# One dense head fewer, and one gathered head more, in the last block of an eight-block tower

## What was changed

The number of dense heads by block.

`DHS` gives the dense heads of each block: four in blocks 0 to 6, three in block 7. Block 7 then has 96 dense chunks instead of 128, and 5 x 4 = 20 items instead of 16, of which 8 still lie in body 6. Its 12 others are spread over the first 0.75 of body 7 (8 over the first 0.5 before). The attention of block 6 fills the first 0.75 of that body, and that of block 7 starts at 0.75 (0.51 before). Pair 1, still the late one, now holds a dense and a gathered head. In the top-k of block 7, one head's stair is left out, and the selection of gathered heads is done in couples of two, two and one. For all blocks, the store of the three bf16 parts of the dense scores goes out as three DMAs instead of one. Buffers of the gathered heads are sized for five.

```diff
-DH = 4
-GH = H - DH
+DHS = [4, 4, 4, 4, 4, 4, 4, 3]
+DMAX, GMAX = max(DHS), H - min(DHS)
...
-LEAD = 8
+LEAD = [8, 8, 8, 8, 8, 8, 8, 8]
+LEAD_AT = 0.5
+LAST_TO = 0.75
...
-LAST_BACK_AT = 0.51
+LAST_BACK_AT = 0.75
...
+def couples(b):
+    return [(h, min(2, H - h)) for h in range(DHS[b], H, 2)]
...
-PARTS[NB - 1, 0], PARTS[NB - 1, 1] = [2, 3, 0], [1]
+LATE = (DHS[NB - 1] - 1) // 2
+PARTS[NB - 1, 0], PARTS[NB - 1, 1] = [p for p in (2, 3, 0, 1) if p != LATE], [LATE]
...
-        line += even(("dense",), CHUNKS, 0.0, 1.0, 0)
+        line += even(("dense",), DHS[c] * NCHUNK, 0.0, 1.0, 0)
...
-    if 0 <= c < NB:
-        line += even(("gather",), BEATS * (ITEMS - LEAD), 0.0, 1.0 - LEAD / ITEMS, 1)
-    if 0 <= c + 1 < NB:
-        line += even(("gather",), BEATS * LEAD, 1.0 - LEAD / ITEMS, 1.0, 1)
+    here = ITEM0[c + 1] - ITEM0[c] - LEAD[c] if 0 <= c < NB else 0
+    ahead = LEAD[c + 1] if 0 <= c + 1 < NB else 0
+    turn = here / (here + ahead) if 0 <= c < NB - 1 else 1.0 - LEAD_AT if c < 0 else LAST_TO
+    if here:
+        line += even(("gather",), BEATS * here, 0.0, turn, 1)
+    if ahead:
+        line += even(("gather",), BEATS * ahead, turn, 1.0, 1)
...
-                    sp.dma_start(split[b % 2, 0:3, :, :, here].rearrange("s h p n -> p (s h) n"),
-                                 stage[:, 0:3, :, :].rearrange("p s h n -> p (s h) n")).then_inc(parts_out, 16)
+                    for r in range(3):
+                        sp.dma_start(split[b % 2, r, 0:dh, :, here].rearrange("h p n -> p h n"), stage[:, r, 0:dh, :]).then_inc(parts_out, 16)
...
-                if p < DH // 2:
-                    sp.wait_ge(dkv_out, 32 * (b * DH + 2 * p + 2))
-                else:
+                if 2 * p < DHS[b]:
+                    sp.wait_ge(dkv_out, 32 * min(HEAD0[b] + 2 * p + 2, HEAD0[b + 1]))
+                if 2 * p + 1 >= DHS[b]:
                     for r in range(OUTS):
-                        sp.wait_ge(kvo_out[r], 16 * (ITEMS // OUTS) * (b + 1))
+                        sp.wait_ge(kvo_out[r], 16 * len(range(r, ITEM0[b + 1], OUTS)))
```

More of the change, by code:

```diff
@@ L28 @@
 NCHUNK = NK * NK // P
-CHUNKS = DH * NCHUNK
-ITEMS = NT * GH
+HEADS = [(b, hd) for b in range(len(DHS)) for hd in range(DHS[b])]
+HEAD0 = [sum(DHS[:b]) for b in range(len(DHS) + 1)]
+CHUNKS = len(HEADS) * NCHUNK
+ITEM0 = [NT * sum(H - dh for dh in DHS[:b]) for b in range(len(DHS) + 1)]
 GROUP = 4
@@ L42, with top_stages, stair_at @@
 TOP_TO = 0.93
-LAST_BACK_AT = 0.51
+LAST_BACK_AT = 0.75
 BEATS = 6
-TOP = ["max_a", "max_b", "at_a", "at_b", "logs", "drop_a", "drop_b", "next_a", "next_b", "nat_a", "nat_b", "cast", "cand", "candi",
-       "cmax", "cat", "cdrop", "cnext", "clast", "worth", "hots0", "hots1", "hots2", "hots3", "eq0", "idx0", "eq1", "idx1", "wgt"]
-STAIR_AT = {"hots1": 0, "hots2": 1, "hots3": 2, "eq0": 3}
+def couples(b):
+    return [(h, min(2, H - h)) for h in range(DHS[b], H, 2)]
+def top_stages(b):
+    return (["max_a", "max_b", "at_a", "at_b", "logs", "drop_a", "drop_b", "next_a", "next_b", "nat_a", "nat_b", "cast", "cand", "candi",
+             "cmax", "cat", "cdrop", "cnext", "clast", "worth"] + [f"hots{hd}" for hd in range(DHS[b])]
+            + [f"{name}{k}" for k in range(len(couples(b))) for name in ("eq", "idx")] + ["wgt"])
+TOP = [top_stages(b) for b in range(len(DHS))]
+LOG_AT = {"drop_b": range(0, 4), "next_a": range(4, DMAX)}
+def stair_at(b):
+    after = TOP[b].index("hots0") + 1
+    return {TOP[b][after + hd]: hd for hd in range(DHS[b])}
 SLOT_STAGES = 4
@@ L102, in stage_uses @@
     elif key[0] == "top":
[L103 to L107, removed]
+        names = TOP[key[1]]
+        t, k = divmod(k, len(names))
+        if names[k] in LOG_AT and LOG_AT[names[k]].start < DHS[key[1]]:
+            yield key + (t, "log", LOG_AT[names[k]].start), "X"
+        if names[k] in stair_at(key[1]):
+            yield key + (t, "stair", stair_at(key[1])[names[k]]), "X"
     elif key[0] == "dense":
         n = k
-        if n < NB * CHUNKS:
+        if n < CHUNKS:
             yield ("L", n), "L"
@@ L131, in body_order @@
     if 0 <= c + 1 < NB:
-        line += even(("top", c + 1), NT * len(TOP), 0.0, TOP_TO, 4)
+        line += even(("top", c + 1), NT * len(TOP[c + 1]), 0.0, TOP_TO, 4)
     if 0 <= c - 1 < NB - 1:
@@ L265, in tower @@
         key_at = sb("key_at", [P, NK, TOPK], BF16)
-        best16 = sb("best16", [P, 2, DH, TOPK], BF16)
-        worth = sb("worth", [P, DH, 2, TOPK], BF16)
+        best16 = sb("best16", [P, 2, DMAX, TOPK], BF16)
+        worth = sb("worth", [P, DMAX, 2, TOPK], BF16)
         fsum = sb("fsum", [P, 2, H])
-        picked = sb("picked", [P, DH, NC])
+        picked = sb("picked", [P, DMAX, NC])
         ident16 = sb("ident16", [P, P], BF16)
         spread = sb("spread", [P, 4, P], BF16)
-        logs = sb("logs", [P, DH, 2, NK])
-        rest = sb("rest", [P, DH, P])
+        logs = sb("logs", [P, DMAX, 2, NK])
+        rest = sb("rest", [P, DMAX, P])
         hots = [sb(f"hots{i}", [P, 2 * NK, TOPK], BF16) for i in range(HOTS)]
-        stage = sb("stage", [P, 4, DH, P], BF16)
+        stage = sb("stage", [P, 4, DMAX, P], BF16)
         tile = sb("tile", [P, TILES, T], BF16)
@@ L283, in tower @@
         block_rows = sb("block_rows", [P, RING, GROUP, 2 * D])
-        inv = [sb(f"inv{i}", [P, NT, DH]) for i in range(2)]
-        idx = [sb(f"idx{i}", [P, NT, GH * TOPK], U32) for i in range(2)]
-        wgt = [sb(f"wgt{i}", [P, NT, GH * TOPK]) for i in range(2)]
+        inv = [sb(f"inv{i}", [P, NT, DMAX]) for i in range(2)]
+        idx = [sb(f"idx{i}", [P, NT, GMAX * TOPK], U32) for i in range(2)]
+        wgt = [sb(f"wgt{i}", [P, NT, GMAX * TOPK]) for i in range(2)]
         rows = sb("rows", [P, SLOTS, TOPK, 2 * D])
@@ L291, in tower @@
         kept = nc.dram_tensor("kept", (NB, P, NT, H // 2, 2, 2, D), F32, kind="Internal").ap()
-        split = nc.dram_tensor("split", (2, 4, DH, P, T), BF16, kind="Internal").ap()
+        split = nc.dram_tensor("split", (2, 4, DMAX, P, T), BF16, kind="Internal").ap()
         names = ["X0", "X1", "L0", "L1", "L2", "S0", "S1"]
@@ L340, in item @@
         def item(G):
-            b, g = divmod(G, ITEMS)
-            t, h = divmod(g, GH)
+            b = max(k for k in range(NB) if ITEM0[k] <= G)
+            t, h = divmod(G - ITEM0[b], H - DHS[b])
             return b, t, h
@@ L370, in top @@
                 for t in range(NT):
-                    s, k, here = Steps(TOP), b * NT + t, slice(t * P, (t + 1) * P)
+                    s, k, here, dh = Steps(TOP[b]), b * NT + t, slice(t * P, (t + 1) * P), DHS[b]
                     yield from s.to("cat")
                     sp.wait_ge(parts_ready, k + 1)
-                    sp.dma_start(split[b % 2, 0:3, :, :, here].rearrange("s h p n -> p (s h) n"),
-                                 stage[:, 0:3, :, :].rearrange("p s h n -> p (s h) n")).then_inc(parts_out, 16)
+                    for r in range(3):
+                        sp.dma_start(split[b % 2, r, 0:dh, :, here].rearrange("h p n -> p h n"), stage[:, r, 0:dh, :]).then_inc(parts_out, 16)
                     yield from s.to("idx0")
-                    at.wait_free(sp, "top", b, t, "stair", DH - 1)
-                    sp.dma_start(split[b % 2, 3, :, :, here].rearrange("h p n -> p h n"), stage[:, 3, :, :]).then_inc(stairs_out, 16)
+                    at.wait_free(sp, "top", b, t, "stair", dh - 1)
+                    sp.dma_start(split[b % 2, 3, 0:dh, :, here].rearrange("h p n -> p h n"), stage[:, 3, 0:dh, :]).then_inc(stairs_out, 16)
                     yield from s.end()
             def load_tile(u):
-                b, hd, q = u // (CHUNKS // 2), u % (CHUNKS // 2) // (NCHUNK // 2), u % (NCHUNK // 2)
-                if u % (CHUNKS // 2) == 0:
-                    sp.wait_ge(parts_out, 16 * NT * (b + 1))
+                head, q = divmod(u, NCHUNK // 2)
+                b, hd = HEADS[head]
+                if hd == 0 and q == 0:
+                    sp.wait_ge(parts_out, 48 * NT * (b + 1))
                     sp.wait_ge(stairs_out, 16 * NT * (b + 1))
@@ L422, in load_rows @@
                     sp.wait_ge(block_used, (k - RING + 1) * GROUP)
-                row = k * GROUP * P % (DH * NK * NK)
+                row = HEADS[k * GROUP // NCHUNK][1] * NK * NK + k * GROUP % NCHUNK * P
                 sp.dma_start(block_rows[:, k % RING, :, :],
@@ L431, in dense @@
                     load_tile(u)
-                for n in range(NB * CHUNKS + 4):
-                    if n % 2 == 0 and n // 2 + AHEAD < NB * CHUNKS // 2:
+                for n in range(CHUNKS + 4):
+                    if n % 2 == 0 and n // 2 + AHEAD < CHUNKS // 2:
                         load_tile(n // 2 + AHEAD)
                     k = (n + 2) // GROUP
-                    if (n + 2) % GROUP == 0 and RING <= k < NB * CHUNKS // GROUP:
+                    if (n + 2) % GROUP == 0 and RING <= k < CHUNKS // GROUP:
                         load_rows(k)
@@ L440, in dense @@
```

(120 more changed lines are left out.)

8 lines of the change are left out of this document (4 added, 4 removed).

## The computation

```python
# x: 8 blocks of 512 ids
sim = einsum('pbnhd,pkhd->pbnhk', q, pk_keys)      # 2 halves, 8 heads, 64 keys each
scores, idx = top_k(sim, 16)
index = idx[0][..., :, None] + 64 * idx[1][..., None, :]
score = scores[0][..., :, None] + scores[1][..., None, :]
final_scores, pk_idx = top_k(score, 16)            # 16 of 256 sums
w = softmax(final_scores)
k = einsum('bnhk,bnhkd->bnhd', w, keys_table[ind])     # ind: row of a 4096-row table per head
v = einsum('bnhk,bnhkd->bnhd', w, values_table[ind])
out = softmax(causal(q2 @ k^T)) @ v @ Wo               # 8 heads of 64
```

## The kernel as it stood

| | |
|---|---|
| median of three runs | 3189.78 us |
| profiled execution, its own time | 3189.9 us |
| its span | 3188.1 us |
| busy: PE, DVE, ACT, POOL | 75%, 82%, 59%, 67% |
| mean granted TensorE clock | 0.905 |
| row gathers on POOL (L481) | x2048, 2112.2 us |

### Its profile

How to read it: one execution, slowest core, us unless ns; L and a number is a source line. 1 busy time by engine, 2 the same in 40 slices (tenths; PEclk the granted TensorE clock), 3 DMA queues, 4 the chain that set the end, 5 groups by cost and what they waited for, 6 DMA issues and landing times.

```text
span 3188.1 us, 44314 instructions
## 1 busy us (share of the span) xinstructions
PE 2386.7 (75%) x10660; PEld 1203.6 (38%) x10848; DVE 2627.5 (82%) x9185; ACT 1885.0 (59%) x5105; POOL 2143.0 (67%) x2084
## 2 busy tenths in 40 slices
PE   5443567777868877788867888688877877778897
PEld 2322233343433343344433444334443433334444
DVE  2899599978989889888989889898989899985442
ACT  1224355556755676467755677467664666668764
POOL 1177777777776777677776777677775777777400
PEclk7656789989998999899999999899999999999997
DMA  2122434443443443344443434334432444444331
GB/s 65 33 57 60 117 102 116 116 117 111 116 117 102 128 116 110 100 113 135 115 117 98 121 111 117 107 105 131 123 99 85 121 123 120 119 115 139 106 96 35
DMA packets 440336, 337.48 MB, mean 106 GB/s; under 512 B 184400, under 2 KB 402192, under 8 KB 440080
## 3 DMA queue, kind: packets, MB, share of 16 engines
q1 hardware_dynamic: 372176, 197.46, 21.7%
q0 software_dynamic: 66560, 136.45, 15.4%
q10 hardware_dynamic: 1344, 0.72, 0.1%
HBM read 299.84 MB, written 34.60 MB: 105 GB/s over the span
## 4 chain that ended last, share of the span: by engine, by line
DVE 36%; PE 33%; issue 12%; POOL 12%; ACT 7%; DMA 1%; SPq 0%; DVEq 0%; another core or an unknown queue 0%; ACTq 0%; POOLq 0%
PE acc L685 12%; POOL rows L481 12%; DVE dprob L1174 6%; DVE kvo L1185 4%; PE L L676 3%; DVE bestf L1154 3%; DVE besti L1043 3%; PE L L689 3%; PE X L491 3%; DVE hot L1149 2%; ACT turned L882 2%; DVE hots L1143 2%; PE S L498 2%; PE X L649 2%; PE X L665 2%
## 5 line engine op out<-in xcount | busy, mean ns | idle before, releaser
L481 POOL DMA_INDIRECT rows<-in_table,idx x2048 | 2112.2, 1031 | 822.1 <-issue 614.2
L685 PE MATMUL acc<-dprob,block_rows 128*128 128x512 f32 x2048 | 1117.3, 629 | 90.4 <-issue 52.0
L1174 DVE SCALAR_TENSOR_TENSOR dprob<-L,dprob 128x512 f32<-128x512 f32 x1024 | 697.2, 682 | 270.2 <-PE L L689 168.3
L858 ACT ACTIVATE dprob<-L 128x512 f32<-128x512 f32 x1024 | 614.0, 601 | 375.7 <-PE L L676 334.8
L882 ACT ACTIVATE turned<-rows,wgt 128x128 f32<-128x128 f32 x2048 | 705.5, 496 | 62.3 <-DMA rows<-in_table,idx 50.1
L676 PE MATMUL L<-tile,spread 128*128 128x512 bf16 x889 | 354.2, 398 | 320.8 <-DVE dprob L1174 317.2
L685 PEld LDWEIGHTS acc<-dprob,block_rows 128*128 128x128 f32 x2048 | 405.3, 202 | 115.3 <-issue 67.8
L689 PE MATMUL L<-tile,spread 128*128 128x512 bf16 x971 | 386.1, 398 | 27.8 <-ACT dprob L858 18.2
L676 PEld LDWEIGHTS L<-tile,spread 128*128 128x128 bf16 x1024 | 103.6, 101 | 619.6 <-DVE dprob L1174 321.9
L1185 DVE TENSOR_REDUCE kvo<-turned 128x128 f32<-128x2048 f32 x128 | 291.5, 2277 | 26.7 <-ACT turned L882 26.6
L712 ACT ACTIVATE wide<-X 128x512 f32<-128x512 f32 (+3 forms) x352 | 165.0, 469 | 161.5 <-PE X L491 130.7
(11 more groups left out here) (142 smaller groups left out, 2952.9 us busy)
## 6 DMA issues: line engine op xcount, KB each, us to landing
block_rows<-in_dense SPq DMA_DIRECT2D x256, 256.0 KB
tile<-split SPq DMA_DIRECT2D x1024, 64.0 KB
rows<-in_table,idx POOLq DMA_INDIRECT x2048
kvp<-kept SPq DMA_DIRECT2D x32, 512.0 KB
split<-stage SPq DMA_DIRECT2D x32, 384.0 KB
rel<-in_rel SPq DMA_DIRECT2D x8, 1024.0 KB, 5.8
kept<-kvo SPq DMA_DIRECT2D x128, 64.0 KB
kept<-dkv SPq DMA_DIRECT2D x64, 128.0 KB
```

Source lines behind the costliest of these rows:

```text
L481: pool.indirect_dma_start(rows[:, G % SLOTS, s, :], None, d["table"], bass.IndirectOffsetOnAxis(idx[b % 2][:, t, k:k + 1], 0)).then_inc(ro ...
L685: mm(acc[:, :], block_rows[:, k % RING, j, :], dprob[v % 3][:, :], start=(v % NCHUNK == 0), stop=(v % NCHUNK == NCHUNK - 1)).then_inc(bloc ...
L858: fn(dprob[n % 3][:, :], at.bank("L", n)[:, :], ACT.Exp).then_inc(at.free("L", n), 1)
L1174: V.scalar_tensor_tensor(mine[:, :], at.bank("D", v)[:, :], float(TOPK) + 0.5, mine[:, :], ALU.is_gt, ALU.mult).then_inc(at.free("D", v), 1)
```

## Expected

GpSimd's gathers were taken to bound the last block's body: last gather near 3082 us, 18 us to the attention (3100), 71 plus 5 us to 3176, a 42 us tail to 3218; predicted 3216 us, range 3194 to 3238.

## Measured

The kernel now needs 1.0% more time.

The kernel took 3222.9 us (median of four runs, 3220.7 to 3224.74) against 3189.91 us for the kernel before in the same session: ratio 1.0102, 95% interval 1.0086 to 1.0118, so 1.0% slower. The profiled execution took 3220.7 us with a span of 3218.9 us, 30.8 us longer than the span before; the mean granted TensorE clock was 0.897.

A forecast was written before the change was run, and what follows sets the result against it.

The forecast's parts named there:

- The rate and the end of the gathers: Last block's body: GpSimd takes 1.27 us per gather, 64 more take 81 us; last gather near 3082 instead of 3001.
- 18 us from the last gather to the attention: After the last gather: scaling, sum, store and load of the first pair add about 18 us, up to 3100.
- The stretch behind it: From 3100 to the dense loop's end: 120 us less 39 x 1.25 is 71, plus 5 for waits, ending at 3176.
- The tail behind the dense loop: After the dense loop, with the last pair's store and load: about 42 us, unchanged.
- The 40 us of TensorE saved is hidden under the gathers: Last block: dropping 32 dense chunks at 1.25 us saves TensorE 40 us, which the gathers hide.
- The way out that was named: If GpSimd were ahead or its gathers shrank: last body's first three quarters end near 3047, not 3092; kernel 3172 us.
- The smaller pieces: Three smaller stores of split scores and the last block's altered top-k: a few microseconds either way.

## Review

### Why the prediction was right, and which step of it was not

**Main cause: 64 more indirect DMAs on an engine that had no pause.** The changed kernel is 1.0% slower (ratio 1.0102, 3222.9 us against 3189.91) because in the last body, the stretch of program order that works the last block, GpSimd issues one gather every 1.25 us without a break, before and after the change. Four more items (an item is one token tile of one gathered head, 16 gathers) moved its last gather from 3000.5 to 3079.1 us. ScalarE, which scales the fetched rows, waited for them, and with it the engines that share its order: TensorE was busy 12 to 14 of 20 us there. The last block's attention, which needs every gathered head stored, loaded its first pair of heads at 3095.9 instead of 3026.2. With four of that body's items fetched by one plain transfer each, all else as changed, the kernel took 3181.02 us, 0.996 of the kernel before, and ScalarE's 40.8 us of idle time before the scaling went to 0.0; these items were still scaled, summed and stored, so it is the gathers and not that work. With 64 gathers added to the kernel before and nothing else, 3270.57 us, ratio 1.0248.

**The rate and the end of the gathers: right.** It was read that GpSimd needed 1.27 us per gather, all its own issue, and that 64 more would end near 3082. They ended at 3080.0, 1.25 us apart:

```profile
L509 POOL DMA_INDIRECT rows<-in_table,idx x161 | 151.9, 943 | 49.1 <-issue 49.1
```

This is GpSimd's group of 2880:3100 in the changed kernel; (151.9 + 49.1) / 161 = 1.25 us. GpSimd counted as 68% busy over the span; it was "issue" between its gathers, and not a wait, that told it was full. The DMA engines meanwhile were only 0.26 to 0.36 busy in the windows 2960:2980 and 3020:3040. The Trainium skill's "Perfetto Trace Analysis", section "What 'DMA-bound' means", counts a kernel as DMA-bound also when the issuing engine's own track is solid with DMA slices, which are descriptor generation and not data movement; the trace agrees that the issuer was full and not the data path, but GpSimd's track was not solid: its rows filled 15.12 of 20 us, with 0.30 us of gap before each.

**18 us from the last gather to the attention: right.** The forecast put the scaling, the sum, the store and the load of the first pair of heads at 18 us, up to 3100; the load was issued at 3095.9 and the key transposes behind it began at 3099.73.

**The stretch behind it: right sum, by misses that cancel.** From there to the end of the dense loop, forecast were the 120 us of before, less 39 dense chunks (steps of 128 table rows on TensorE) at 1.25 us, plus 5 us for waits between engines, so 76 us, ending at 3176. It ended at 3176.8, but each term was off. From the key transposes on, it had run from 3032 to about 3146 before, 114 us and not 120 (120 counts from the issue of the load, which the 18 us already hold). The 39 chunks took 44.8 us of TensorE's busy time with them (112.27 us before, 67.45 after), 1.15 us each. And the waits grew by 7.9 us, since TensorE, idle for 1.7 us of this stretch before, was idle for 9.7 of 77.1 us after. So it was 114 - 44.8 + 7.9 = 77 us: the start was put 6 us too high, the saving of the chunks 4 us too high and the waits 3 us too low. That the end came out within a microsecond is luck. The tail behind the dense loop, forecast as unchanged, is 36.5 us from the last pair's load in both traces.

**"The 40 us of TensorE saved is hidden under the gathers": wrong.** Only part of it was, and the forecast's own sum did not go by this sentence, as it took 39 chunks off the stretch behind the gathers, 16 of them dropped ones and 23 moved ahead by the later start of the attention. With the attention placed at 0.51 as before, 64 more gathers cost 2.48% with four dense heads and 1.73% with three, so 0.75%, some 24 us, of the saving came through; the two intervals leave 12 us either way. The traces agree: from the last block's first chunk to the end it was 388.4 us with four and 363.0 with three, 25 us less, and 16.1 us of that lie behind the first load, as 16 of the 32 dropped chunks do. Putting the attention at 0.75 gave another 0.71%, some 23 us (1.0173 to 1.0102, in two sessions), as it pulls 23 more chunks into the time in which TensorE waits for gathers anyway; the stretch from the first load to the end was 145.9 us at 0.51 and 123.0 at 0.75. So of the 2.48%, 79 us of 3190, that 64 more gathers cost alone, 24 and 23 us were won back, and the 32 us left are the measured loss. In the kernel before, where TensorE and the gathers kept step, the same placement alone gave nothing (ratio 0.9997).

**The way out that was named: right in size.** If the gathers did not bind, the first three quarters of the last body were to end near 3047 and the kernel at 3172 us. With four items by plain transfers the first load came at 3050.9 and the kernel took 3181.0 us (3177.8 in the profiled execution). The change's trade is sound for TensorE; it is paid on the wrong engine.

**The smaller pieces: no sign of them beyond the noise.** Three stores for one and the altered top-k were put at a few microseconds either way. The last block's first chunk began at 2875.9 us before and at 2879.1 after; these 3.2 us are less than the 10 us by which two executions with the same program up to there differed (the changed kernel, and the changed kernel with the attention placed early). No run has these pieces alone.

### What to carry to other kernels

Before moving work from one engine to another, look at the receiver's pace in the stretch where the work lands: gaps put down to "issue", with no wait between, meant here that it was full at 75% busy, and each added gather moved its end by about its whole period (78.6 us for 64). Then ask who needs the last result: here three pairs of attention stood behind the last gather, and with 64 gathers added and nothing else the first load and the end both moved by 76 us. Work that cannot be avoided behind such a wait should be kept short by placing all else ahead of it; that gave some 23 us here, and nothing measurable in the kernel before, where there was no wait to fill.

### What the runs showed of the hardware

For the same bytes, the time on GpSimd differed by a factor of 34. In the run with four items fetched plainly, one DMA of 1 MB took GpSimd 0.59 us, where the 16 gathers that bring the same 1 MB take 16 x 1.25 = 20 us. Whether this goes by the number of DMAs, by their being indirect or by the pieces that each is made of, no run separates. The pace of the gathers did not follow the load on the DMA engines: GpSimd was busy 15.12 of 20 us with 17 gathers both in 2880:2900 of the changed kernel, at a DMA share of 0.62, and in 2960:2980, at 0.26.

A gather's row ends before its data is there: the last gather's row ends at 3080.0 in the changed kernel, and ScalarE, idle for 3.43 us, began to scale that item at 3081.6:

```profile
3081.60 1.38 ACT L919 ACTIVATE turned<-rows,wgt 128x128 f32<-128x128 f32 x4 [3.43 <-issue]
```

The Trainium skill's "Perfetto Trace Analysis", section "DMA Instruction — SWDGE (GPSIMD)", says that the reported end is that of descriptor generation and not of the transfer; the 1.6 us here are in line with it, though the profile names no releaser for this wait. It names one in the changed kernel with the attention placed early: there the chain goes from an item's last gather row, which ended at 3066.9, over 2.54 us of transfer from 3067.16 on, to the scaling at 3070.09.

TensorE's granted clock fell in the stretch in which the engines waited for gathers: 0.83, 0.83 and 0.74 in the windows of 2960, 3020 and 3060, with TensorE 12.16 to 14.22 of 20 us busy, and 1.00 from 3120 to 3180. The two levels are 2.4 GHz (1.00) and 1.2 GHz (0.50, as in 3200:3218 of this trace); a window between them had part of its time at each. The windows from 2880 to 3120 lack 29 us of full clock together, against 2 us in the kernel before; the means, 0.897 of 3218.9 us and 0.905 of 3188.1 us, differ by the same 29 us, so the fall of the mean comes from this stretch. The run with four items fetched plainly was at 0.91 to 1.00 over 2880:3040.
